# Attention scores from two float32r parts, two heads on the row halves of the array

## The edit

Q and K are stored as two float32r parts. Three products of parts make 48 rows (50 with the maxima), and the rows of a head start at partition 0 or at 64, so a stage holds two heads side by side and two behind each other. The tiles for the maxima alternate between the sides. The identity for the masks becomes a pair of half identities of 64 rows, and each mask takes two matmuls in place of one. The split of Q and K in the front becomes one operation on ScalarE and one on VectorE, in place of two and three. The rows of ones under K start at row 32 of each half and are written ahead of the loads; the maxima are put in by four transfers of a step in place of two. At the end of a step up to four tiles may follow the weighing of the values, in place of two. The loop over the four tables in layer 0 is unrolled on TensorE.

```diff
-PARTS = 3
-Q_ROWS = (0, 0, 0, 1, 1, 2)
-K_ROWS = (0, 1, 2, 0, 1, 0)
+PARTS = 2
+Q_ROWS = (0, 0, 1)
+K_ROWS = (0, 1, 0)
 SROWS = len(Q_ROWS) * HD
 BROWS = SROWS + 2
+ROWS = 64
+SIDES = P // ROWS
...
+    for a in range(2):
+        row = (p % ROWS + ROWS * a)[:, None]
+        c[:, C_HALF + P * a:C_HALF + P * (a + 1)] = row == p[None, :]
...
-    for h in range(QUAD):
+    for j in range(QUAD // SIDES):
         for qt in range(QT):
             n = (qt + 1) * P if causal else SEQ
             for half in range((n + CHUNK - 1) // CHUNK):
-                units.append((h, qt, half, n <= CHUNK, half * CHUNK, min(CHUNK, n - half * CHUNK)))
+                for side in range(SIDES):
+                    h = QUAD // SIDES * side + j
+                    units.append((h, qt, half, n <= CHUNK, half * CHUNK, min(CHUNK, n - half * CHUNK)))
...
                     for n, part in enumerate(rows):
                         src = parts[part, bass.ds(it * QUAD * HD, QUAD * HD), :]
-                        sp.dma_start(stage[l][st][n * HD:(n + 1) * HD], src.rearrange("(h d) t -> d h t", d=HD))\
-                          .then_inc(s, DMA)
+                        for side in range(SIDES):
+                            r = ROWS * side + n * HD
+                            sp.dma_start(stage[l][st][r:r + HD].bitcast(F32),
+                                         src.rearrange("(j e d) t -> e d j t", e=SIDES, d=HD)[side]).then_inc(s, DMA)
...
-                        act.wait_ge(S["qk_r"], START + (QKT * i if ot < 2 else n - 1))
                         act.wait_ge(S[f"qk_out{ot % 2}"], START + DMA * (QKT // 2 * i + ot // 2))
-                        src, b = banks[4 + ot % 2], bqk[:, l, ot:ot + 1]
-                        act.activation(qf[:, ot % 2], src, ACT.Identity, bias=b).then_inc(S["qk_f"], 1)
-                        act.activation(qs[:, ot % 2, 0], src, ACT.Identity, bias=b).then_inc(S["qk_f"], 1)
+                        act.activation(qsr[:, ot % 2, 0], banks[4 + ot % 2], ACT.Identity, bias=bqk[:, l, ot:ot + 1])\
+                           .then_inc(S["qk_f"], 1)
...
-                        dve.wait_ge(S["qk_f"], START + 2 * (n + 1))
-                        dve.tensor_tensor(qr[:, a], qf[:, a], qs[:, a, 0], ALU.subtract).then_inc(S["qk_r"], 1)
-                        dve.wait_ge(S["qk_r"], START + n + 1)
-                        then(dve.tensor_copy(qs[:, a, 1], qr[:, a]))
-                        dve.tensor_tensor(qs[:, a, 2], qr[:, a], qs[:, a, 1], ALU.subtract).then_inc(S["qk_3"], 1)
+                        dve.wait_ge(S["qk_f"], START + n + 1)
+                        dve.scalar_tensor_tensor(out=qsr[:, a, 1], in0=banks[4 + a], scalar=bqk[:, l, ot:ot + 1],
+                                                 in1=qs[:, a, 0], op0=ALU.add, op1=ALU.subtract).then_inc(S["qk_lo"], 1)
...
+            def mask(o, of, r):
+
+                for a in range(2):
+                    last = pe.matmul(o, halfb[r:r + ROWS, a], of[r:r + ROWS, a], start=False, stop=a == 1)
+                return last
...
                 h, qt, _, _, k0, n = UNITS[l][k]
+                side, j = divmod(h, QUAD // SIDES)
+                r = ROWS * side
                 diagonal = l == 1 and k0 + n == (qt + 1) * P
-                ins = pe.matmul(o[:, 0:n], qst[l][st][0:SROWS, h, qt * P:(qt + 1) * P],
-                                kst[l][st][0:SROWS, h, k0:k0 + n], start=True, stop=not diagonal)
+                ins = pe.matmul(o[:, 0:n], qst[l][st][r:r + SROWS, j, qt * P:(qt + 1) * P],
+                                kst[l][st][r:r + SROWS, j, k0:k0 + n], start=True, stop=not diagonal)
                 if diagonal:
-                    ins = pe.matmul(o[:, n - P:n], idb[:, :], upb[:, :], start=False, stop=True)
+                    ins = mask(o[:, n - P:n], upb, r)
...
-                    for n in range(2):
-                        h = 2 * p + n
-                        ins = pe.matmul(pair[p][:, n, off:], kst[l][st][0:BROWS, h, kt * P:(kt + 1) * P],
-                                        qst[l][st][0:BROWS, h, qh * CHUNK + off:(qh + 1) * CHUNK],
+                    for side in range(SIDES):
+                        r = ROWS * side
+                        ins = pe.matmul(pair[p][:, side, off:], kst[l][st][r:r + BROWS, p, kt * P:(kt + 1) * P],
+                                        qst[l][st][r:r + BROWS, p, qh * CHUNK + off:(qh + 1) * CHUNK],
                                         start=True, stop=not diagonal)
-                        if diagonal:
-                            ins = pe.matmul(pair[p][:, n, off:off + P], idb[:, :], lob[:, :], start=False, stop=True)
+                    for side in range(SIDES if diagonal else 0):
+                        ins = mask(pair[p][:, side, off:off + P], lob, ROWS * side)
                     ins.then_inc(S["s_ready"], 1)
...
-                        tiles(g, 1)
+                        tiles(g, 1, 2 if g < nb else 4)
```

More of the change, by code:

```diff
@@ L33 @@
 F32 = mybir.dt.float32
+F32R = mybir.dt.float32r
 BF16 = mybir.dt.bfloat16
@@ L66 @@
 POS = 4
-LOADS = len(Q_ROWS) + len(K_ROWS) + 1
+LOADS = SIDES * (len(Q_ROWS) + len(K_ROWS)) + 1
+MLOADS = 2 * SIDES
 DMA = 16
@@ L78 @@
 C_KARR = C_KCOL + 1
-C_UP = C_KARR + EXPERTS
-C_LO = C_UP + P
-C_ALL = C_LO + P
+C_HALF = C_KARR + EXPERTS
+C_UP = C_HALF + 2 * P
+C_LO = C_UP + 2 * P
+C_ALL = C_LO + 2 * P
 def constants():
@@ L91, in constants @@
     c[:, C_KARR:C_KARR + EXPERTS] = np.arange(1, EXPERTS + 1)
-    c[:, C_UP:C_UP + P] = np.where(p[None, :] > p[:, None], MASKED, 0.0)
-    c[:, C_LO:C_LO + P] = np.where(p[:, None] > p[None, :], MASKED, 0.0)
+    for a in range(2):
+        row = (p % ROWS + ROWS * a)[:, None]
+        c[:, C_HALF + P * a:C_HALF + P * (a + 1)] = row == p[None, :]
+        c[:, C_UP + P * a:C_UP + P * (a + 1)] = np.where(p[None, :] > row, MASKED, 0.0)
+        c[:, C_LO + P * a:C_LO + P * (a + 1)] = np.where(row > p[None, :], MASKED, 0.0)
     return c
@@ L138, in __call__ @@
             self.eng.wait_ge(self.sem, self.start + self.n)
-CHAIN = [62, 20]
+CHAIN = [54, 12]
 START = 2
+ONES = [[3, 5, 7], [8, 10, 12]]
 PROJECT = 2
@@ L151, in dram @@
         return nc.dram_tensor(name, shape, dt).ap()
-    qp = [dram(f"q_parts{l}", [PARTS, BATCH * DIM, SEQ], BF16) for l in range(2)]
-    kp = [dram(f"k_parts{l}", [PARTS, BATCH * DIM, SEQ], BF16) for l in range(2)]
+    qp = [dram(f"q_parts{l}", [PARTS, BATCH * DIM, SEQ]) for l in range(2)]
+    kp = [dram(f"k_parts{l}", [PARTS, BATCH * DIM, SEQ]) for l in range(2)]
     vp = [dram(f"v_ones{l}", [STEPS, SEQ, QUAD * VW]) for l in range(2)]
@@ L178, in program @@
         karr = cst[:, C_KARR:C_KARR + EXPERTS]
-        idb = sb("idb", [P, P], BF16)
-        upb = sb("upb", [P, P], BF16)
-        lob = sb("lob", [P, P], BF16)
+        halfb = sb("halfb", [P, 2, P], BF16)
+        upb = sb("upb", [P, 2, P], BF16)
+        lob = sb("lob", [P, 2, P], BF16)
+        flat_at = nc.sbuf_base
         wqkv = sb("wqkv", [P, KT, 3 * DIM])
@@ L194, in program @@
         qwt = sb("qwt", [P, KT, PLANES, WORDS], I32)
-        STAGE = QUAD * SEQ + QT * QUAD * VW
+        SIDE_WORDS = QUAD // SIDES * SEQ
+        STAGE = 2 * SIDE_WORDS + QT * QUAD * VW
         FRONT_WORDS = 20480
+        arena_at = nc.sbuf_base
         arena = sb("arena", [P, FRONT_WORDS + STAGE])
@@ L211, in take, with stage @@
                 return a if dt == F32 else a.bitcast(dt)
-        def stage(at, on=arena):
-            a = Layout(at, FRONT_WORDS + STAGE, on)
-            q, k = (a.take(QUAD * SEQ, BF16).rearrange("p (h t) -> p h t", h=QUAD) for _ in range(2))
+        def stage(name, at, on=arena, base=arena_at):
+            q, k = (nc.alloc_sbuf_tensor_at(f"{n}_{name}", [P, QUAD // SIDES, SEQ], F32R,
+                                            offset=base + 4 * (at + i * SIDE_WORDS))
+                    for i, n in enumerate(("qst", "kst")))
+            a = Layout(at + 2 * SIDE_WORDS, FRONT_WORDS + STAGE, on)
             return q, k, a.take(QT * QUAD * VW).rearrange("p (k w) -> p k w", k=QT)
         flat = wqkv[:, :, :].rearrange("p k n -> p (k n)")
-        qst, kst, vst = zip(*(zip(stage(FRONT_WORDS), second, stage(STAGE)) for second in (stage(0), stage(0, flat))))
+        first, third = stage("first", FRONT_WORDS), stage("third", STAGE)
+        qst, kst, vst = zip(*(zip(first, second, third)
+                              for second in (stage("second0", 0), stage("second1", 0, flat, flat_at))))
         pr = Layout(2 * STAGE).take(2 * QUAD * CHUNK).rearrange("p (a h t) -> p a h t", a=2, h=QUAD)
@@ L237, in program @@
         xnt = fr.take(KT * CHUNK).rearrange("p (k t) -> p k t", k=KT)
-        qf = fr.take(2 * CHUNK).rearrange("p (a t) -> p a t", a=2)
-        qr = fr.take(2 * CHUNK).rearrange("p (a t) -> p a t", a=2)
-        qs = fr.take(2 * PARTS * CHUNK, BF16).rearrange("p (a c t) -> p a c t", a=2, c=PARTS)
+        qs = fr.take(2 * PARTS * CHUNK).rearrange("p (a c t) -> p a c t", a=2, c=PARTS)
+        qsr = qs.bitcast(F32R)
```

(56 more changed lines are left out.)

## The program it belongs to

```python
x = L0_attn_x
xn = _layernorm(x, axis=-1)
x = x + attn0(xn) + ffn0(xn)
xn = _layernorm(x, axis=-1)
x = x + attn1(xn) + ffn1(xn)

# the attention of a block; block 1 puts -inf where key > query
scores = jnp.einsum('bhqd,bhkd->bhqk', q, k) * scale
probs = jax.nn.softmax(scores, axis=-1)
ctx = jnp.einsum('bhqk,bhkd->bhqd', probs, v)
```

## The kernel as it stood

| | |
|---|---|
| median time, us | 2301.54 |
| span of the profiled execution, us | 2290.9 |
| TensorE busy | 2073.8 us, 91% |
| weight loads busy | 804.3 us, 35% |
| VectorE busy | 1449.7 us, 63% |
| ScalarE busy | 965.1 us, 42% |
| mean granted TensorE clock | 0.958 of full speed |
| maxima tiles, 96 rows, bf16 | x1488, 489.5 us, 368 ns each |
| transposed scores, 98 rows, bf16 | x1552, 445.5 us, 367 ns each |
| weighing of the values, float32 | x3104, 390.4 us, 575 ns each |
| row maxima on VectorE | x1472, 877.3 us, 650 ns each |

### Profiler output for the unedited kernel

One profiled execution on the slowest core, in us unless ns is written; L12 is line 12 of the kernel. 1 busy time (PEld: TensorE's weight loads), 2 busy tenths in 40 slices (PEclk: granted clock), 3 DMA queues, 4 the chain that ended last, 5 costly groups with the idle time before them and its releaser, 6 DMA issues. The chain is left out here.

```text
span 2290.9 us, 34583 instructions
## 1 busy us (share of the span) xinstructions
PE 2073.8 (91%) x10480; PEld 804.3 (35%) x10480; DVE 1449.7 (63%) x2678; ACT 965.1 (42%) x1232; POOL 291.2 (13%) x473
## 2 busy tenths in 40 slices
PE   5889885779999999999999999989989999999996
PEld 3445431222222222222222234434434434444432
DVE  4475444557888878888887142333657777777732
ACT  2112010003666667666666621121236555556540
POOL 1000100001111111111111221010012112122220
PEclk9999997788999999999999999999989999999998
DMA  6234257554223422254320052442435345465235
GB/s 214 97 112 114 80 152 124 127 125 93 46 44 55 72 44 46 44 100 75 50 46 7 9 156 85 117 99 76 119 68 86 58 72 86 66 120 86 48 83 166
DMA packets 170599, 198.47 MB, mean 87 GB/s; under 512 B 23537, under 2 KB 117745, under 8 KB 168433
## 3 DMA queue, kind: packets, MB, share of 16 engines
q1 hardware_dynamic: 141544, 144.83, 30.2%
q0 software_dynamic: 20960, 36.22, 7.2%
q10 hardware_dynamic: 7976, 15.69, 2.3%
HBM read 131.12 MB, written 65.01 MB: 86 GB/s over the span
## 5 line engine op out<-in xcount | busy, mean ns | idle before, releaser
L712 ACT ACTIVATE arena<-pair 128x1024 f32<-128x1024 f32 (+3 forms) x896 | 790.1, 930 | 481.1 <-PE pair L1276 306.5
L900 DVE TENSOR_REDUCE mx<-bank 128x1 f32<-128x512 f32 x1472 | 877.3, 650 | 171.8 <-PE bank L1082 128.5
L1082 PE MATMUL bank<-arena 96*128 96x512 bf16 (+1 forms) x1488 | 489.5, 368 | 4.5 <-DVE mx L900 2.2
L1276 PE MATMUL pair<-arena 98*128 98x512 bf16 (+3 forms) x1552 | 445.5, 367 | 27.5 <-issue 21.5
L1290 PE MATMUL bank<-arena 128*32 128x512 f32 (+3 forms) x3104 | 390.4, 575 | 5.1 <-ACT cx L610 4.7
L1082 PEld LDWEIGHTS bank<-arena 96*128 96x128 bf16 x1488 | 122.8, 97 | 392.4 <-DVE mx L900 248.6
L543 POOL DMA_DIRECT2D ctx<-cx x256 | 125.4, 491 | 896.2 <-ACT cx L610 868.2
L1075 PE MATMUL pair<-arena,wqkv 128*128 128x512 f32 x512 | 232.1, 604 | 5.2 <-ACT arena L610 3.0
L1276 PEld LDWEIGHTS pair<-arena 98*128 98x128 bf16 x1552 | 147.8, 99 | 206.9 <-issue 38.7
L900 DVE TENSOR_REDUCE mmx<-bank 128x1 f32<-128x128 f32 (+3 forms) x256 | 116.0, 486 | 52.8 <-PE bank L1085 52.5
L658 ACT ACTIVATE arena<-pair,bqk 128x512 f32<-128x512 f32 x64 | 44.0, 687 | 248.8 <-PE pair L1075 168.3
(11 more groups left out here) (128 smaller groups left out, 1562.4 us busy)
## 6 DMA issues: line engine op xcount, KB each, us to landing
arena<-q_parts SPq DMA_DIRECT2D x162, 128.0 KB, 4.3
arena<-k_parts SPq DMA_DIRECT2D x162, 128.0 KB, 7.1
v_ones<-arena SPq DMA_DIRECT2D x32, 512.0 KB, 3.2
arena<-v_ones SPq DMA_DIRECT2D x27, 512.0 KB, 9.8
q_parts<-arena SPq DMA_DIRECT2D x32, 384.0 KB, 2.6
k_parts<-arena SPq DMA_DIRECT2D x32, 384.0 KB, 2.5
wqkv<-code_halves SPq DMA_DIRECT2D x9, 1024.0 KB
res<-arena SPq DMA_DIRECT2D x32, 256.0 KB, 2.0
```

Of the source, the lines that this page charges most:

```text
L712: act.activation(pr[:, g % 2, 2 * p:2 * p + 2, off:], pair[p][:, :, off:], ACT.Exp, scale=SCALE).then_inc(S["e_done"], 1)
L900: dve.reduce_max(o, tile[:, 0:n], AX).then_inc(A[l]["a_used"], 1)
L1082: ins = pe.matmul(o[:, 0:n], qst[l][st][0:SROWS, h, qt * P:(qt + 1) * P], kst[l][st][0:SROWS, h, k0:k0 + n], start=True, stop=not diagonal)
L1276: ins = pe.matmul(pair[p][:, n, off:], kst[l][st][0:BROWS, h, kt * P:(kt + 1) * P], qst[l][st][0:BROWS, h, qh * CHUNK + off:(qh + 1) * CHUNK],
```

## Expected

TensorE paced both attentions; VectorE would become layer 0's limit and layer 1's step fall to 30 us (VectorE floor 26.7). 2301 - 62 - 60 gave about 2180 us; predicted 2185, range 2110 to 2350.

## Measured

New time over old: 1.0134, so slower.

The changed kernel takes 2331.61 us (median of 4 runs, 2318.95 to 2335.93) against 2295.26 us before (2287.6 to 2319.21): a ratio of 1.0134, 95% interval [1.0071, 1.0198]. It is slower by about 1.3% by this ratio (1.6% by the two medians), where faster by 5% was forecast. Its profiled execution lasts 2334.3 us, with a mean granted clock of 0.933 against 0.958.

The account below looks back on a forecast made before the run.

Parts of the forecast that it names:

- A float32r matmul takes one pass, like bf16, and the halves overlap: Score matmuls of both attentions: assumed, shown by no row; two transposed scores then take 0.22 us.
- TensorE could do a group in about 2.1 us: Layer 0 attention: with paired scores and some saving on maxima tiles, a group's TensorE time falls from 2.83 us.
- VectorE's 2.48 us becomes the limit; a step of layer 0 falls from 45.4 to 41.5 us: Layer 0 attention: VectorE's maxima bound each of 16 groups, allowing for ring bubbles; 62 us less over 16 steps.
- its bubble: Layer 0 attention: allowance for bubbles at the ring of three banks, within the step of about 41.5 us.
- A step of layer 1 falls from 33.8 to 30 us: Layer 1 attention, 12 steps: score time halves from 15.8 to 7.9 us, less masks and loads; 60 us less.
- The allowance for masks and loads in the 30 us: Layer 1 step: 64 more mask matmuls, 3.5 us if nothing overlaps, plus "some more" for four-byte weight loads.
- the sum: Whole kernel: 2301 - 62 - 60, about 2180 us, from the two attention stages' savings.
- The projections stay bound by their matmuls, so the shorter split of Q and K gives little: Projections: little gain expected from the shorter split, with no figure; bytes loaded per step unchanged.
- The rival: Both attentions: halves do not overlap or float32r needs two passes; about 2370 us; slower in all given 0.25.
- Its price for the masks (56 us): Rival case: extra masks cost 56 us, added with heavier weight loads to unchanged score time.

## Review

### Why the prediction was wrong

**The outcome and its main cause.** The forecast was 2185 us, faster by 5%; the kernel came out at 2331.6 us against 2295.3, slower by 1.3% (ratio 1.0134). That lies inside the range that was given, but the direction was wrong. What ate the gain is float32r in place of bf16 on TensorE, for matmuls that use half of the rows. With everything else kept and only the parts held in bf16 the changed kernel took 2156.3 us, 175 us less, a ratio of 0.9393 to the kernel before. In the two profiles that difference is 183.3 us (2334.3 to 2151.0): 87.7 in attention 1, 54.8 in attention 0, 20.6 in the first front with the tables, 19.8 in the front of layer 1, 0.4 at the end. An attention has 15 full steps in these stretches. In attention 1 such a step at the full clock is 2.5 us shorter where both load almost nothing (32.1 to 29.6), 38 us for 15, and the time at half clock falls by 92 us (143 to 51), half of which is 46 us. Attention 0 is nearly all step: 15 times 3.3 us (45.0 to 41.7).

**A float32r matmul takes one pass, like bf16, and the halves overlap.** Both assumptions held. A float32r score left one record, as in bf16, and in the middle of a group it lasted 0.39 us (0.38 in bf16). Two tiles of 48 rows ran beside each other, and the pair behind them came 0.33 us later, less than the 0.44 us of two bf16 matmuls in a row before. What was not like bf16 is the weight load. The forecast named it for layer 1 only, as part of an allowance without a figure of its own, and gave it no term in layer 0. The load of 128 columns took 188 ns in float32r and 92 ns in bf16, and three distances on TensorE were longer by about that difference: the first tile after the weighing of the values lasted 0.49 us (0.39 in bf16), the next pair came after 0.33 us (0.22), the values began 0.43 us after the last tile (0.32). That the load is what lengthens them is read from the timelines; no run changed the load alone. The Trainium skill, page "TensorE: Matmul & The Clock Gate", section "Weight-path perf modes", says that the fast weight load reads 128 columns of weights as four chunks and is on where the type isn't float32. If float32r counts as float32 there, its loads are the slow kind, and the trace agrees: 188 ns against 92.

**TensorE could do a group in about 2.1 us.** Mis-sized. A group is a sixteenth of a step: four maxima tiles, four transposed scores and one weighing of the values. With VectorE's maxima cut to half their columns, so that it no longer held TensorE up, groups of layer 0 started every 2.44 us and a step took 39.9 us. The eight scores of a group need about 1.4 us around the 1.00 us of the values, not 1.1.

**VectorE's 2.48 us becomes the limit; a step of layer 0 falls from 45.4 to 41.5 us.** The right mechanism, but its bubble was mis-sized: the groups started every 2.70 us. The maxima tiles pass through three banks, and a group's last tile has to wait until VectorE has emptied one. So a loop runs over the freed bank, the last tile, the values and the next tile, and two of the distances above, each 0.10 us longer than in bf16, lie on it; VectorE idled 0.21 us a group. With bf16 parts the groups started every 2.49 us. A whole step, with its end, was 46.6 us before, 45.0 after and 41.7 with bf16 parts. Attention 0 gained 19.5 us where 62 were forecast.

**A step of layer 1 falls from 33.8 to 30 us.** It did not fall. The 33.8 us were an average that holds time at half clock; at the full clock a step took 31.6 to 33.1 us before and 32.1 to 33.6 us after, and 37.6 us as it ran (564.3 us for 15). The allowance for masks and loads in the 30 us was too small for float32r; with bf16 parts the step was 29.6 us. With half the maxima the changed kernel's step was 30.4 us and that of the kernel before 30.3, so TensorE's own work in the step had not become shorter. The second mask matmul cost 0.11 us where it could be read at the full clock, in the front of layer 1; with single masks attention 1 stood at half clock, 66.5 us a step, so what they would give there stays open.

**The clock had no term in the sum, and that decided the sign.** Attention 1 lost 56.3 us. Its granted clock went from 0.97 to 0.87, from 31 to 143 us at half clock, and half of the 112 us more is 56. Without that the two profiles, now 43 us apart, would by this estimate be some 13 us apart the other way. TensorE was busy 91% of attention 1 against 94% before, so a busy share tells little. Of those 112 us, 92 went when the parts were held in bf16, on the same rows and in the same order; 20 stayed. So most of it came with float32r, and why it does is open. The rows matter too: the kernel before with 32 rows in place of 96, and the same number and width of matmuls in bf16, stood at half clock for all of both attentions (1390.6 and 1077.7 us) and took 3551.7 us. The order matters as well: the changed kernel with neighbouring matmuls on the same half took 2618.6 us in its shortest execution, at a clock of 0.82 and 0.68 in the attentions, and with masks of 128 rows among the matmuls of 48 it stayed at half clock for all of attention 1 and took 2784.0 us. Less waiting did not help: with half the maxima the clock of attention 1 was 0.85. What exactly tips the clock between these orders was not settled.

**The projections stay bound by their matmuls, so the shorter split of Q and K gives little.** Wrong both ways. The first front with the tables fell by 22.7 us. A chunk of it took 71.2 us against 78.7, with TensorE busy for 70 us in both: one VectorE operation and one of ScalarE in place of three and two. Kernel before, then after (length, busy us of PE, PEld, DVE, ACT and POOL with their instructions, granted clock, share of DMA, GB/s; so too below):

```profile
185.00:263.70 78.70, 69.92 (x221) 35.53 (x220) 43.86 (x103) 13.07 (x22) 5.70 (x5) 0.96 0.48 123
```

```profile
172.00:243.20 71.20, 70.02 (x222) 35.53 (x221) 35.52 (x87) 8.35 (x14) 5.69 (x5) 0.98 0.56 151
```

Not all of the 22.7 us need be the split's: the loop over the tables was unrolled too, and the kernel before with 32 rows, which has the old split and the unrolled loop, took 519.9 us there (534.3 before, 511.6 after).

The front of layer 1 rose by 26.0 us, 19.6 of them in its last chunk, where maxima tiles stand between the float32 matmuls of the projections. The last chunk at the full clock, in the kernel before, after, with bf16 parts, and in the changed kernel with single masks:

```profile
1592.90:1681.00 88.10, 83.46 (x258) 36.77 (x256) 48.25 (x89) 19.65 (x35) 8.43 (x5) 1.00 0.38 96
```

```profile
1557.10:1664.80 107.70, 103.08 (x290) 40.24 (x288) 41.66 (x73) 15.15 (x27) 8.52 (x6) 1.00 0.32 88
```

```profile
1467.40:1569.60 102.20, 97.51 (x290) 35.76 (x288) 41.45 (x74) 15.16 (x27) 8.52 (x6) 1.00 0.20 65
```

```profile
1550.30:1654.50 104.20, 99.52 (x258) 37.41 (x256) 41.72 (x74) 15.14 (x27) 8.51 (x6) 1.00 0.31 91
```

There are 48 such tiles, 32 of them with a mask. The second masks are 3.5 of the 19.6 us. The rest is the tile itself: from the start of the last two projection matmuls before a tile of 512 columns without a mask to the start of the next one behind it took 1.13 us with 96 rows, 1.37 with 48 rows in bf16 and 1.48 in float32r. Ahead of this chunk TensorE waited 13.3 us for the new VectorE operation of the split, which now reads the PSUM bank itself; before the change it waited 2.2 us there, for ScalarE's part of the split.

**The rival.** The way to slower that was named, halves that do not overlap or two passes, did not happen. Its price for the masks (56 us) was near the loss of attention 1 by accident.

### What to carry to other kernels

Packing small matmuls onto row halves pays only if everything around them keeps up: price the weight load of the type as well as its passes, and look for each place where a matmul starts with nothing before it on its rows. Read the granted clock of each stretch before and after a change to the rows in use or to the type; with few rows it can stay at half for a whole stage while TensorE is busy all the time. Where two parts of bf16 are precise enough, they were the better choice here by 175 us.

### What the runs showed of the hardware

- Rows in use move the granted clock at an unchanged count and width of bf16 matmuls, with TensorE busy at least as much: 0.98 and 0.97 in the two attentions with 96 and 98 rows (97% and 94% busy), 0.50 throughout with 32 and 34 (99.8% and 98.9%).
- With the same matmuls in another order over the two halves, the clock in attention 0 went from 0.97 to 0.82 while a step at the full clock kept its length (45.0 and 45.1 us).
- With the same matmuls in the same order on 48 rows, the clock in attention 1 was 0.87 in float32r and 0.95 in bf16.
- A load of 128 columns of weights on 48 rows took 188 ns in float32r and 92 ns in bf16; on 96 rows of bf16 it took 97 ns.
- A tile of 512 columns put between float32 matmuls of 128 rows took 0.24 us more with 48 rows than with 96 in bf16, and 0.35 us more with 48 rows in float32r.
